# Criss-cross attention on eight cores: the row stage's splits, queries and stored exponentials arranged anew

**Trace summary.** The page is one execution under the profiler, slowest core; times in us unless marked ns, Lnnn a source line. Parts: engine busy times, 40 slices in busy tenths (PEclk is TensorE's granted clock), DMA queues, the critical chain, the costliest instruction groups (busy, mean ns, idle before and its releaser), DMA issues.

```text
span 517.0 us, 11458 instructions; the slowest of 8 cores (513.5 to 517.0 us)
## 1 busy us (share of the span) xinstructions
PE 496.9 (96%) x3575; PEld 479.5 (93%) x3575; DVE 321.7 (62%) x533; ACT 209.8 (41%) x617; POOL 105.0 (20%) x127
## 2 busy tenths in 40 slices
PE   7988888989999999999999999999999999999997
PEld 4877777779999999899999999999999999999997
DVE  3899999677777876465544555555544455555452
ACT  5876667778788888721111111111111111111110
POOL 1065655554334430120000000000000000000000
PEclk8989999899999999999999999999999999999999
DMA  8989982538766668877666666776677767676433
GB/s 214 322 306 331 266 221 60 138 85 211 186 172 172 179 171 209 240 209 242 196 195 196 194 195 203 216 213 208 202 212 209 202 204 215 199 217 205 152 123 122
DMA packets 41481, 103.51 MB, mean 200 GB/s; under 512 B 5840, under 2 KB 14032, under 8 KB 41424
## 3 DMA queue, kind: packets, MB, share of 16 engines
q1 hardware_dynamic: 41424, 102.79, 68.5%
HBM read 80.35 MB, written 22.41 MB: 199 GB/s over the span
## 4 chain that ended last, share of the span: by engine, by line
PE 77%; DVE 9%; issue 5%; DMA 4%; SPq 3%; ACT 1%; DVEq 0%; POOL 0%; ACTq 0%; POOLq 0%
PE bank L578 16%; PE bank L525 14%; PE bank L597 13%; PE bank L598 13%; PE bank L602 13%; DVE q_rows L745 5%; PE bank L449 3%; PE bank L495 3%; SPq L297 2%; DMA xa<-xt 2%; DVE nmax_row L733 2%; DMA xc<-x 1%; DMA e_in<-row_exps 1%; DVE xa_lo L721 1%; PE bank L477 1%
## 5 line engine op out<-in xcount | busy, mean ns | idle before, releaser
L597 PE MATMUL bank<-mix_hi,w_v_hi 128*128 128x384 f32 x384 | 131.5, 342 | 0.0
L889 DVE SCALAR_TENSOR_TENSOR xo<-bank,bias_out,xo 128x384 f32<-128x384 f32 x96 | 59.2, 616 | 113.5 <-PE bank L602 112.4
L598 PE MATMUL bank<-mix_hi,w_v_lo 128*128 128x384 f32 x384 | 129.2, 336 | 0.0
L687 ACT COPY pt_rows<-bank 96x384 f32<-96x384 f32 x24 | 11.4, 475 | 220.6 <-PE bank L449 220.6
L525 PE MATMUL bank<-pt_cols,xc 128*128 128x96 f32 x768 | 91.9, 276 | 1.3 <-DMA xc<-x 0.6
L525 PEld LDWEIGHTS bank<-pt_cols,xc 128*128 128x128 f32 x768 | 88.6, 192 | 2.2 <-issue 2.1
L578 PEld LDWEIGHTS bank<-pt_rows,xr 96*128 96x128 f32 x768 | 88.9, 192 | 0.0
L578 PE MATMUL bank<-pt_rows,xr 96*128 96x96 f32 x768 | 88.9, 274 | 0.0
L602 PE MATMUL bank<-mix_lo,w_v_hi 128*128 128x384 f32 x384 | 82.3, 335 | 0.0
L439 POOL TENSOR_TENSOR e_in<-e_in,factor_t 96x384 f32<-96x384 f32 x24 | 21.3, 886 | 263.0 <-DMA e_in<-row_exps 243.7
L598 PEld LDWEIGHTS bank<-mix_hi,w_v_lo 128*128 128x128 f32 x384 | 72.2, 188 | 0.0
(11 more groups left out here) (64 smaller groups left out, 569.2 us busy)
## 6 DMA issues: line engine op xcount, KB each, us to landing
xc<-x SPq DMA_DIRECT2D x96, 192.0 KB, 3.5
xr<-x SPq DMA_DIRECT2D x96, 192.0 KB, 5.0
xo<-xt SPq DMA_DIRECT2D x24, 768.0 KB, 6.4
out<-xo SPq DMA_DIRECT2D x23, 768.0 KB, 4.0
xa<-xt SPq DMA_DIRECT2D x18, 768.0 KB, 9.3
xa<-xt SPq DMA_DIRECT2D x24, 192.0 KB, 6.7
row_exps<-e_rows SPq DMA_DIRECT2D x24, 144.0 KB, 4.9
e_in<-row_exps SPq DMA_DIRECT2D x24, 144.0 KB, 4.2
```

What stands on the lines that cost most here:

```text
L597: nc.tensor.matmul(y, w_v[0][:, k, cols], mix_hi[g % 2][:, k, :], start=k == 0, stop=False)
L598: nc.tensor.matmul(y, w_v[1][:, k, cols], mix_hi[g % 2][:, k, :], start=False, stop=False)
L889: nc.vector.scalar_tensor_tensor(xo[g % 2][:, m, :], bank[C_Y[n % len(C_Y)]][:, 0:TOK], bias_out[:, m:m + 1], xo[g % 2][:, m, :], ALU.add, ...
```

**Old kernel.**

| What | Value |
|---|---|
| Time, median of 3 runs | 522.95 us (520.58 to 539.37) |
| Profiled execution: its time | 518.5 us |
| Profiled execution: span of the slowest core | 517.0 us |
| PE busy, whole span | 496.9 us (96%) |
| DVE busy, whole span | 321.7 us (62%) |
| ACT busy, whole span | 209.8 us (41%) |
| POOL busy, whole span | 105.0 us (20%) |
| 26 to 50 us: PE, DVE, ACT, POOL busy, of 24.00 us | 20.53, 23.63, 16.99, 14.32 |
| 26 to 50 us: DMA share, GB/s | 0.94, 316 |
| 130 to 175 us: PE, DVE, ACT busy, of 45.00 us | 44.88, 34.05, 37.09 |
| 240 to 400 us: PE, DVE, ACT busy, of 160.00 us | 160.00, 81.60, 24.07 |

**Reference program.**

```python
q = einsum('bhwc,cd->bhwd', x, Wq) + bq          # d = 64
k = einsum('bhwc,cd->bhwd', x, Wk) + bk
v = einsum('bhwc,cd->bhwd', x, Wv) + bv
sv = where(eye, -1e30, einsum('bhwc,bgwc->bhwg', q, k))   # columns
sh = einsum('bhwc,bhuc->bhwu', q, k)                      # rows
a = softmax(concatenate([sv, sh], -1), -1)
y = einsum('bhwg,bgwc->bhwc', a[..., :H], v) + einsum('bhwu,bhuc->bhwc', a[..., H:], v)
return y * gamma + x
```

**Modification.**

- Groups 0 and 1, instead of 0 to 5, are loaded and split in four pieces; the others are loaded whole and split by two engines for each part.
- The shares are cut by columns of the flattened 1,536: ScalarE rounds the first 896 (768 before), VectorE the other 640; VectorE subtracts the first 1,024 (768 before), GpSimd the other 512.
- VectorE makes the queries of the rows from the projection's PSUM bank, with the bias added, instead of copying them from the kept keys and queries in SBUF.
- VectorE's order in a step is high part, low part, maximum, queries; it was high part, maximum, queries, low part.
- All 24 groups of row exponentials have their own SBUF buffer, and they are stored behind the last load of xt in the queue. The first loads of the column stage stand ahead of the last two stores.
- Six of the xc pads and both pt_cols pads are gone, and the column mix uses 96 partitions instead of 128.

```diff
-    XA, HL, QR, ER, PC = 6, 4, 4, 6, 3
-    PADS = 6 + XC
-    FIRST = XA
+    XA, HL, QR, PC = 6, 4, 4, 3
+    PADS = 4
+    FIRST = 2
...
-    e_rows = [a.tensor(f"e_rows{i}", [W, R, L]) for i in range(ER)]
+    e_rows = [a.tensor(f"e_rows{i}", [W, R, L]) for i in range(GR)]
...
-    HI_ACT, HI_DVE, LO_DVE, LO_POOL = (0, 2), (2, KC), (0, 2), (2, KC)
+    HI_CUT, LO_CUT = 896, 1024
+    HI_ACT, HI_DVE, LO_DVE, LO_POOL = slice(0, HI_CUT), slice(HI_CUT, KC * TOK), slice(0, LO_CUT), slice(LO_CUT, KC * TOK)
...
     # sync engine
-        pipeline(GR, [(XA, load_xa), (0, load_first_xc), (-4, keep_exps)])
+        for g in range(GR):
+            load_xa(g)
+        for g in range(GR):
             if g >= GR - 2:
                 for s in range(S):
                     load_xc(g - (GR - 2), s)
+            keep_exps(g)
...
     # tensor engine
         def project_kq(g):
             if g >= len(A_KQ):
                 pe.wait_ge(kq_kept, g - len(A_KQ) + 1)
+                pe.wait_ge(q_rows_made, g - len(A_KQ) + 1)
...
-                    last = nc.tensor.matmul(bank[B_Z[s]][:, k * H:(k + 1) * H], xc[n % XC][:, k * P:(k + 1) * P],
-                                            pt_cols[i % 2][:, s * H:(s + 1) * H], start=True, stop=True)
+                    last = nc.tensor.matmul(bank[B_Z[s]][:, k * H:(k + 1) * H], xc[n % XC][0:H, k * P:(k + 1) * P],
+                                            pt_cols[i % 2][0:L, s * H:(s + 1) * H], start=True, stop=True)
...
     # vector engine
         def split_low(g):
-            for ks in pieces(g, LO_DVE):
-                for k in range(ks.start, ks.stop):
-                    wait_hi(dve, g, k)
...
+            for at in pieces(g, LO_DVE):
+                wait_hi(dve, g, at.start // TOK)
+                if g >= FIRST:
+                    wait_hi(dve, g, (at.stop - 1) // TOK)
...
         def move_q_rows(g):
 
+            if g == 0:
+                dve.wait_ge(bias_kq_loaded, 16)
+
             dve.wait_ge(kq_kept, g + 1)
             if g >= QR:
                 dve.wait_ge(row_scores_made, g - QR + 1)
-            nc.vector.tensor_copy(q_rows[g % QR][:, :], kq[D:P, g * TOK:(g + 1) * TOK]).then_inc(q_rows_made, 1)
-
-        pipeline(GR, [(2, within(split_high, FIRST, GR)), (-3, within(max_rows, 0, LATE)), (-1, move_q_rows),
-                      (-2, within(max_rows, LATE, GR)), (2, split_low), (0, scale_bias)])
+            nc.vector.tensor_scalar(q_rows[g % QR][:, :], bank[A_KQ[g % len(A_KQ)]][D:P, 0:TOK], bias_kq[D:P, :], None,
+                                    ALU.add).then_inc(q_rows_made, 1)
+
+        pipeline(GR, [(2, within(split_high, FIRST, GR)), (2, split_low), (-3, within(max_rows, 0, LATE)), (-1, move_q_rows),
+                      (-2, within(max_rows, LATE, GR)), (0, scale_bias)])
```

More of the change, by code:

```diff
@@ L78, in criss_cross_attention @@
     FIRST_W_V = GC - KC
-    assert GR % ER == 0 and FIRST <= XA
+    assert FIRST <= XA
     e_scratch = nc.dram_tensor("row_exps", (GR, W, R * L), FP32, kind="Internal").ap()
@@ L185, in criss_cross_attention @@
     row_exps_made = sem("row_exps_made")
-    row_exps_kept = sems("row_exps_kept", ER)
+    row_exps_kept = sem("row_exps_kept")
     nmax_turned = sem("nmax_turned")
@@ L226, in criss_cross_attention, with flat @@
     stored = sems("stored", 2)
-    HI_ACT, HI_DVE, LO_DVE, LO_POOL = (0, 2), (2, KC), (0, 2), (2, KC)
+    HI_CUT, LO_CUT = 896, 1024
+    HI_ACT, HI_DVE, LO_DVE, LO_POOL = slice(0, HI_CUT), slice(HI_CUT, KC * TOK), slice(0, LO_CUT), slice(LO_CUT, KC * TOK)
+    def flat(tile):
+        return tile[:, :, :].rearrange("c k t -> c (k t)")
     def pieces(g, share):
-        return [slice(k, k + 1) for k in range(KC)] if g < FIRST else [slice(*share)]
+        return [slice(k * TOK, (k + 1) * TOK) for k in range(KC)] if g < FIRST else [share]
     def split_count(g, k, from_first):
@@ L247, in wait_hi @@
     def wait_hi(eng, g, k):
-        if g < FIRST or k < HI_ACT[1]:
+        if g < FIRST or k * TOK < HI_CUT:
             eng.wait_ge(hi_act_made, split_count(g, k, True))
-        else:
+        if g >= FIRST and (k + 1) * TOK > HI_CUT:
             eng.wait_ge(hi_dve_made, split_count(g, k, False))
     def wait_lo(eng, g, k):
-        if g < FIRST or k < LO_DVE[1]:
+        if g < FIRST or k * TOK < LO_CUT:
             eng.wait_ge(lo_dve_made, split_count(g, k, True))
-        else:
+        if g >= FIRST and (k + 1) * TOK > LO_CUT:
             eng.wait_ge(lo_pool_made, split_count(g, k, False))
@@ L291, in load_xa @@
             if g >= XA:
-                wait_lo(sp, g - XA, LO_DVE[1] - 1)
-                wait_lo(sp, g - XA, LO_POOL[1] - 1)
+                for k in range(KC):
+                    wait_lo(sp, g - XA, k)
             if 0 < g < FIRST:
@@ L311, in keep_exps @@
             sp.wait_ge(row_exps_made, g + 1)
-            sp.dma_start(e_scratch[g], e_rows[g % ER][:, :, :].rearrange("w r l -> w (r l)")).then_inc(
-                row_exps_kept[g % ER], 16)
-        def load_first_xc(g):
+            sp.dma_start(e_scratch[g], e_rows[g][:, :, :].rearrange("w r l -> w (r l)")).then_inc(row_exps_kept, 16)
+        for g in range(GR):
+            load_xa(g)
+        for g in range(GR):
             if g >= GR - 2:
@@ L334, in load_exps @@
             if g == 0:
-                for i in range(ER):
-                    sp.wait_ge(row_exps_kept[i], GR // ER * 16)
+                sp.wait_ge(row_exps_kept, GR * 16)
             if g >= 2:
@@ L392, in split_low, with make_constants @@
         def split_low(g):
-            wait_hi(pool, g, LO_POOL[1] - 1)
+            wait_hi(pool, g, KC - 1)
             if g >= HL:
                 pool.wait_ge(kq_made, g - HL + 1)
[L396 to L400, removed]
+            nc.gpsimd.tensor_tensor(flat(xa_lo[g % HL])[:, LO_POOL], flat(xa[g % XA])[:, LO_POOL],
+                                    flat(xa_hi[g % HL])[:, LO_POOL].bitcast(FP32), ALU.subtract).then_inc(lo_pool_made, 1)
+        def make_constants():
             nc.gpsimd.memset(ident[:, :], 0.0)
@@ L408, in make_constants @@
                                     pattern=[[-1, L]], channel_multiplier=1).then_inc(consts_made, 1)
[L411 to L422, removed]
+        make_constants()
+        pool.wait_ge(consts_made, 1)
+        for i in range(2):
+            nc.gpsimd.memset(q_cols[i][D:P, :, :], 0.0).then_inc(padded, 1)
+            nc.gpsimd.memset(k_cols[i][D:P, :, :], 0.0).then_inc(padded, 1)
+        pool.wait_ge(padded, PADS)
+        for g in range(FIRST, GR):
+            split_low(g)
         pool.wait_ge(kq_kept, GR)
@@ L615, in split_high @@
                 act.wait_ge(kq_made, g - HL + 1)
-            for ks in pieces(g, HI_ACT):
-                wait_xa(act, g, ks.stop - 1)
-                nc.scalar.copy(xa_hi[g % HL][:, ks, :], xa[g % XA][:, ks, :]).then_inc(hi_act_made, 1)
+            for at in pieces(g, HI_ACT):
+                wait_xa(act, g, at.start // TOK)
+                nc.scalar.copy(flat(xa_hi[g % HL])[:, at], flat(xa[g % XA])[:, at]).then_inc(hi_act_made, 1)
         def keep_kq(g):
@@ L629, in exp_rows @@
             act.wait_ge(row_max_made, g + 1)
-            if g >= ER:
-                act.wait_ge(row_exps_kept[g % ER], (g // ER) * 16)
             for r in range(R):
                 row = g * R + r
-                last = nc.scalar.activation(e_rows[g % ER][:, r, :], bank[A_S[g % len(A_S)]][0:W, r * L:(r + 1) * L], ACT.Exp,
+                last = nc.scalar.activation(e_rows[g][:, r, :], bank[A_S[g % len(A_S)]][0:W, r * L:(r + 1) * L], ACT.Exp,
                                             bias=nmax_row[:, row:row + 1], accum_out=sum_row[:, row:row + 1])
@@ L646, in keep_col @@
                 act.wait_ge(row_scores_made, GR)
-                for j in range(ER):
-                    act.wait_ge(row_exps_kept[j], GR // ER * 16)
+                act.wait_ge(row_exps_kept, GR * 16)
             act.wait_ge(col_mixed[s], i + 1)
@@ L712, in split_high @@
                 dve.wait_ge(kq_made, g - HL + 1)
-            ks = slice(*HI_DVE)
-            wait_xa(dve, g, ks.stop - 1)
-            nc.vector.tensor_copy(xa_hi[g % HL][:, ks, :], xa[g % XA][:, ks, :]).then_inc(hi_dve_made, 1)
+            wait_xa(dve, g, KC - 1)
+            nc.vector.tensor_copy(flat(xa_hi[g % HL])[:, HI_DVE], flat(xa[g % XA])[:, HI_DVE]).then_inc(hi_dve_made, 1)
         def split_low(g):
-            for ks in pieces(g, LO_DVE):
-                for k in range(ks.start, ks.stop):
-                    wait_hi(dve, g, k)
-                nc.vector.tensor_tensor(xa_lo[g % HL][:, ks, :], xa[g % XA][:, ks, :],
-                                        xa_hi[g % HL][:, ks, :].bitcast(FP32), ALU.subtract).then_inc(lo_dve_made, 1)
+            for at in pieces(g, LO_DVE):
+                wait_hi(dve, g, at.start // TOK)
+                if g >= FIRST:
+                    wait_hi(dve, g, (at.stop - 1) // TOK)
```

(2 more changed lines are left out.)

**Outcome.** Change in run time: +8.4%.

The changed kernel is slower: ratio 1.0836 to the kernel before, 95% interval 1.0707 to 1.0965. Its first four executions have a median of 631.7 us (563.77, 631.31, 632.1 and 633.53), against 521.77 us (517.73 to 539.37) before; a fifth took 564.05 us. The ratio leaves out the executions in which some cores lay far behind the others and compares only the rest (563.77 and 564.05 us for the changed kernel), so it is smaller than the ratio of the medians. Even in these two, some cores ended at 556 to 562 us with a mean clock of 0.92 to 0.93, the others at 539 to 541 us with 0.96 to 0.97.

What follows compares the result with a forecast made beforehand. The prediction took a ring of waits between vector and scalar engine, 4.6 us a step, to bound the row stage: 18 x 0.9 = 16 us longer, less 2 to 3 us, gives +13 on 522, so 535 us (526 to 542).

Steps and rivals of the forecast that it cites:

- are as before and only shift: Column stage and the rows behind the row stage: claimed unchanged in length, only moved by the +13 us on 522.
- The ring: Row-stage step: high part, low split, row maximum, exponentials, next high part wait in a circle; no buffer loosens it; 4.69 us.
- The step was put at 4.6 us: Row stage: 0.97 high part, 1.28 low split, 0.55 maximum, 0.14 and 1.75 us; 4.69, say 4.6 for overlap.
- eighteen steps: Row stage, group 5's split to group 23's: each step 0.9 us longer, 16 us in all.
- Splitting the early groups whole: Start of the row stage, groups 2 to 5: splitting them whole should give back 2 to 3 us.
- the forecast +13 us: Whole kernel: the row stage's net loss, passed on unchanged by what follows, on 522 us.
- The strongest other way: Row stage: ring slack, TensorE bounds the step at 3.2 us, 10 us less, 512 us; faster was given 0.10.

**Why the prediction was right in its direction and wrong in its size.**

The forecast was slower, 535 us (526 to 542). The kernel came out slower, at 564 us in two executions and at 631 to 634 us in three.

**The main cause of the measured outcome, in three of five executions, is TensorE's clock in the column stage.** The change cut the column mix from 128 to 96 partitions. With 96, a core whose clock fell to 1.2 GHz after a wait for a load stayed there until the last stage's projection began, in all seven such falls that were traced. In the profiled execution this stretched one core's mix from 109.7 to 193.4 us and its span from 538.1 to 629.4 us. In the two executions at 564 us it is the smaller part. With the mix alone put back to 128 partitions the kernel took 545.8 to 549.8 us: the rest of the change, the new order of VectorE's steps above all, costs some 28 us, and the narrow mix the other 15 or so. Three pairs of kernels that differ only in the partitions of the mix and their zero pads show it:

| Order of VectorE | Mix on 128 partitions | Mix on 96 partitions |
|---|---|---|
| maximum before low split, with the rest of the change | 512.5 to 516.7 us (eight of ten; the others 521.2 and 583.0) | 597 to 606 us (four of four) |
| maximum before low split, in the kernel before | 518.5 to 525.4 us (nine of 13; the others 526.5 to 567.2) | 529 to 607 us (four of four) |
| low split before maximum (as changed) | 545.8 to 549.8 us (three of four; the other 590.4) | the changed kernel, 564 to 634 us (five of five) |

The four longest times left out on the left (565.8 to 590.4 us) have four neighbouring cores that fall together, and no trace of them was kept. On 96 partitions it is one to four cores, in no such pattern, in nine of 13 executions.

**The step that failed** is the sentence that the columns and rows behind the row stage "are as before and only shift". They were put at nothing, and they cost another 15 us in the short executions and over 80 us in the long ones. The cut of the mix to 96 partitions stood in the diff, and the prediction doesn't mention it. It takes no instruction away (768 before and after) and shortens none (median 275 ns at full clock in both), so nothing in a count of instructions points to it.

**The ring was seen rightly.** The forecast said that the low split, put ahead of the row maximum, waits for the scalar engine's high part, that the exponentials wait for the maximum, and that the next high part waits for the exponentials, so that no buffer loosens the step. After the change, in the step shown, the vector engine waits 1.83 us and the scalar engine 2.15 us, each for the other. With the mix on 128 partitions, the new order took 546 us (the median of its three shorter executions) and the old one 515 (of its eight), so the new order costs about 32 us; with the rest of the change it costs 28 against the kernel before.

**Two terms of its sum were mis-sized**, both to the same side, so that even the row stage alone would have left the range (545.8 to 549.8 us):

- The step was put at 4.6 us (4.69 summed, less some overlap). It took 4.82 in the step shown and 4.86 on average of sixteen. There is no overlap at the place where the ring changes engines: 0.24 us pass between the end of the scalar engine's high part (61.30 + 0.94) and the low split at 62.48, which the sum left out. On core 0 the sixteen steps from the second to the eighteenth row maximum took 59.6 us before and 77.7 after, 18 us more, where 16 were forecast for eighteen steps.
- Splitting the early groups whole was to give back 2 to 3 us. Instead the first row maximum of core 0 came 4.9 us later (20.12 us before, 25.03 after). With the vector engine's old order and the 128 partitions put back it still came at 22.95 us, so 2.8 us belong to neither. Which part of the early groups' new treatment costs them wasn't tried.

What follows the last step was to add nothing, and on core 0, whose clock held in the mix, it added nothing: its last row maximum starts 22.8 us later, and its span is 21.1 us longer. On cores whose clock held there, the forecast +13 us thus became +21 to +28 us.

**The strongest other way** (the ring slack, TensorE the bound at 3.2 us a step, 512 us) is what happens once the order is put back: steps of 3.13 us with TensorE without a gap. But even then the kernel with 128 partitions is only 1.0% faster than before, 5 us and not 10. On average over the cores its mix begins 7.9 us earlier and ends 6.0 us earlier: part of the gain was spent on the late first maximum, and some 2 us on waits in the mix.

**What stays open.** Nine falls of the clock behind a wait for a load of xc were traced in the mix (waits of 0.62 to 2.09 us): the seven on 96 partitions lasted into the last stage, the two on 128 ended within 8 us. But a wait doesn't always bring a fall: 1.39 us on 96 partitions and 2.17 us on 128 went by without one. What decides isn't known. In all four kernels that have the late stores, TensorE waits 0.9 to 2.2 us for xc on one to six cores some 18 to 26 us after the mix begins; in the two that store as before, no wait there exceeds 0.4 us. So the late stores may bring the waits, but that was not tried alone. The cores at 556 to 562 us in the two short executions, and the full-length falls with the narrow mix alone in the kernel before, were seen in spans and clocks, not in a trace.

**What to carry to other kernels.**

When two engines wait for each other inside one step, the order of the steps in each engine's list matters more than the work in them: follow the waits once around before counting instructions, and put what another engine is waiting for ahead of what waits for that engine. Zero padding that seems idle work may bring TensorE's clock back after a fall: leave a long run of matmuls on 128 partitions unless a run on all cores shows that the narrower one keeps its clock. And look at the spans and clocks of all cores of several executions, since one core that falls sets the time of the kernel.

**What the runs showed of the hardware.**

A TensorE that the profile shows busy without a gap did not get its clock back. From 155 to 280 us, in every stretch shown, core 4 of the changed kernel was busy for all of the time (15.00, 20.00 and 30.00 us) at a granted clock of 0.50. The same mix on zero-padded 128 partitions came back to 1.00 within 8 us in both falls traced. The narrow mix did come back within 8 us from four falls at its very beginning, three of them in the kernel with the old order. On core 4 of the changed kernel twelve products of the column scores, with 128 partitions, stood in a row there (timeline, then stretches of 4 us):

```profile
132.88 2.13 PE L496 MATMUL bank<-k_cols,q_cols 128*96 128x96 f32 x12
```

```profile
132.00:136.00 4.00, 3.54 (x22) 3.40 (x23) 2.06 (x7) 3.06 (x11) 1.70 (x3) 0.62 0.57 162
136.00:140.00 4.00, 4.00 (x38) 4.00 (x38) 3.60 (x10) 2.98 (x12) 1.68 (x3) 0.95 0.45 102
```

Later only six of them stand between the products of the mix. That the twelve made the difference was not tried. In all these cases the clock was at one of two levels, 1.2 or 2.4 GHz, and values between them are stretches that hold both. The Trainium skill ("TensorE: Matmul & The Clock Gate", Part 1: The HAM clock gate) names these two levels, and says that the gate goes by how busy TensorE has been recently, and that activity releases it. The two levels agree with the trace; that being busy is enough does not, and here the measurement decides.

The copy of the queries in the kernel before took 347 ns at the least and 1,764 ns at the median, for the same 64 x 384 elements. In the step at 59.50 us it started while GpSimd's subtraction (59.22 to 61.05 us) was running and ended at 61.26, 0.2 us behind it. Taken from PSUM, the same queries took 621 to 624 ns in all 24 groups. The Trainium skill ("SBUF — State Buffer", Who interferes with whom) says that VectorE and GpSimd share a pair of ports that one instruction holds to its end, and that a copy in SBUF can fall under it. The trace agrees.
